# Curve keys and graph weights in one block, and fewer, larger transfers of keys and coordinates

## What was changed

The two stages become one function and one block. The keys' tensors, which were allotted apart, are now slices of `perm`, a tensor of the graph stage; the digits' table `tab` starts at its beginning and so lies over the coordinates' tensors, for which its memset to 1.0 now waits until the quantised coordinates are stored. The weights' loads are issued behind the coordinates'. DVE does layer 0's weights after the coordinates are quantised, the first half of layer 1's after the keys are computed, and the second half after the table is made. All seven tensors that must be zero are zeroed by POOL. The scratch tensors in memory get another order of axes, with which coordinates are read back in 1 transfer, keys written in 2 and read in 2, where 16, 32 and 2 were. Statements that moved unchanged are cut.

```diff
-def curve_keys(nc, g, d):
+def keys_and_weights(nc, g, d, w):
...
+    room, scratch, at = flat(w.perm).bitcast(F32), flat(w.values), [0]
+
+    def sb(parts, shape, dt, start=None):
+        words = int(np.prod(shape)) // (2 if dt is BF16 else 1)
+        if start is None:
+            start, at[0] = at[0], at[0] + words
+        t = room[0:parts, start:start + words]
+        if dt is not F32:
+            t = t.bitcast(dt)
+        if len(shape) == 1:
+            return t
+        sizes = dict(zip("abc", shape))
+        return t.rearrange(f"p ({' '.join(sizes)}) -> p {' '.join(sizes)}", **sizes)
...
-        co = sb("co", [B, 3, DIM], F32)
...
-        tab = sb("ktab", [LAT * METHODS, RK_ROWS, 4, DIM], BF16)
+        co, fl, gt = (sb(B, [3, DIM], F32) for _ in range(3))
+        qi = sb(B, [3, DIM], I32)
+        tab = sb(LAT * METHODS, [RK_ROWS, 4, DIM], BF16, start=0)
+        rows = sb(LAT * METHODS, [2, DIM], I32)
+        digit = sb(LAT * METHODS, [5, DIM], I32)
+        lo, hi = (sb(B, [3], F32) for _ in range(2))
+        small = sb(B, [12, 3], F32)
+        q = sb(P, [3, NC8], I32)
+        nidx = sb(P, [NC8], I32)
+        X, S = (sb(P, [3, METHODS, NC8], I32) for _ in range(2))
+        M, N, T = (sb(P, [2, NC8], I32) for _ in range(3))
+        K, KH, KL = (sb(P, [METHODS, NC8], I32) for _ in range(3))
+        lin = [scratch[0:64, 1024 * l:1024 * (l + 1)] for l in range(2)]
+        conv = [scratch[0:64, 2048 + P * l:2048 + P * (l + 1)] for l in range(2)]
+        bias = [scratch[0:64, 2304 + l:2305 + l] for l in range(2)]
+        ones = scratch[0:1, 2560:2560 + P]
+        size = [HEADS * NCH * o for o in OUTS]
+        cf, nf = ([scratch[:, first + size[0] * l:first + size[0] * l + size[l]] for l in range(2)]
+                  for first in (2688, 2688 + sum(size)))
+        zeroed = (w.x16, w.apart, w.raw, w.sorted, w.centre, w.centre16, w.full)
...
             @block.sync
-                sp.dma_start(co[:, :, :], d.coords).then_inc(s.loaded, 16)
-                sp.dma_start(nidx[:, :], d.nidx).then_inc(s.loaded, 16)
+                sp.dma_start(co, d.coords).then_inc(s.loaded, 16)
+                sp.dma_start(nidx, d.nidx).then_inc(s.loaded, 16)
+                for l in range(2):
+                    sp.dma_start(lin[l], d.all[f"lin{l}"]).then_inc(s.given, 16)
+                    sp.dma_start(conv[l], d.all[f"conv{l}"]).then_inc(s.given, 16)
+                    sp.dma_start(bias[l], d.all[f"lbias{l}"]).then_inc(s.given, 16)
+                sp.dma_start(w.w3a[:, :, :], d.w3a).then_inc(s.given, 16)
+                sp.dma_start(w.w3b[:, :, :], d.w3b).then_inc(s.given, 16)
+                sp.dma_start(w.quarters[:, :], d.quarters).then_inc(s.given, 16)
+                sp.dma_start(w.w3c[:, :, :], d.w3c).then_inc(s.given, 16)
                 sp.wait_ge(s.quantised, 1)
-                sp.dma_start(d.q_scratch, qi[:, :, :]).then_inc(s.stored, 16)
+                sp.dma_start(d.q_scratch.rearrange("c b n -> b c n"), qi).then_inc(s.stored, 16)
                 sp.wait_ge(s.stored, 16)
-                for b in range(B):
-                    sp.dma_start(q[b * N8:(b + 1) * N8, :, :],
-                                 d.q_scratch[b].rearrange("c (a n) -> a c n", a=N8)).then_inc(s.reloaded, 16)
+                sp.dma_start(q, d.q_scratch.rearrange("c b (a n) -> (b a) c n", a=N8)).then_inc(s.reloaded, 16)
                 sp.wait_ge(s.keyed, 1)
-                for b in range(B):
-                    sp.dma_start(d.keys_hi[b].rearrange("m (a n) -> a m n", a=N8),
-                                 KH[b * N8:(b + 1) * N8, :, :]).then_inc(s.written, 16)
-                    sp.dma_start(d.keys_lo[b].rearrange("m (a n) -> a m n", a=N8),
-                                 KL[b * N8:(b + 1) * N8, :, :]).then_inc(s.written, 16)
-                sp.wait_ge(s.written, 32 * B)
-                sp.dma_start(rows[:, 0, :], d.keys_hi.rearrange("b m n -> (b m) n")).then_inc(s.back, 16)
-                sp.dma_start(rows[:, 1, :], d.keys_lo.rearrange("b m n -> (b m) n")).then_inc(s.back, 16)
+                sp.dma_start(d.keys_hi.rearrange("m b (a n) -> (b a) m n", a=N8), KH).then_inc(s.written, 16)
+                sp.dma_start(d.keys_lo.rearrange("m b (a n) -> (b a) m n", a=N8), KL).then_inc(s.written, 16)
+                sp.wait_ge(s.written, 32)
+                sp.dma_start(rows[:, 0, :], d.keys_hi.rearrange("m b n -> (m b) n")).then_inc(s.back, 16)
+                sp.dma_start(rows[:, 1, :], d.keys_lo.rearrange("m b n -> (m b) n")).then_inc(s.back, 16)
                 sp.wait_ge(s.tabled, 1)
-                sp.dma_start(d.ranktab, tab[:, :, :, :].rearrange("p k t n -> p (k t n)").bitcast(F32)).then_inc(s.kept, 16)
+                sp.dma_start(d.ranktab, flat(tab).bitcast(F32)).then_inc(s.kept, 16)
                 sp.wait_ge(s.kept, 16)

             @block.gpsimd
+                for t in zeroed:
+                    pool.memset(flat(t), 0.0).then_inc(s.zeroed, 1)
+                pool.memset(w.half[:, :], -0.5)
+
+                pool.wait_ge(s.quantised, 1)
+                pool.wait_ge(s.stored, 16)
                 pool.memset(flat(tab), 1.0).then_inc(s.ones, 1)
+
+            @block.tensor
+            def _(pe):
+                pe.wait_ge(s.given, 16 * 10)
+                for l in range(2):
+                    for n in range(2 * HEADS):
+                        pe.matmul(g.ps[:, l, n * OUTS[l]:(n + 1) * OUTS[l]], lin[l][:, P * n:P * (n + 1)],
+                                  conv[l][:, 0:OUTS[l]], start=True, stop=True)
+                    ins = pe.matmul(g.ps[:, 2 + l, 0:1], conv[l], bias[l], start=True, stop=True)
+                ins.then_inc(s.multiplied, 1)
+                for l in range(2):
+                    pe.wait_ge(s.largest, l + 1)
+                    pe.transpose(g.ps[0:1, 4, 0:P], w.scale[:, l:l + 1], g.ident[:, :]).then_inc(s.turned, 1)
+                    pe.wait_ge(s.range, l + 1)
+                    pe.matmul(g.ps[:, 5, 0:1], ones, w.top[:, :], start=True, stop=True).then_inc(s.spread, 1)

             @block.vector
+                def spread_weights(l):
+                    o, products = OUTS[l], [g.ps[:, l, half * HEADS * OUTS[l]:] for half in range(2)]
+                    link(dve.tensor_copy(w.bias[:, l:l + 1], g.ps[:, 2 + l, 0:1]))
+                    for product, whole in zip(products, (cf[l], nf[l])):
+                        link(dve.tensor_tensor(custom(whole, 0, [[NCH * o, HEADS], [o, NCH], [1, o]]),
+                                               custom(product, 0, [[o, HEADS], [0, NCH], [1, o]]),
+                                               custom(w.quarters[:, :], 0, [[0, HEADS], [1, NCH], [0, o]]), ALU.mult))
+                    whole, parts = cf[l], w.wcen[l]
+                    for p in range(3):
+                        link(dve.tensor_copy(flat(parts[:, p]), whole))
+                        if p < 2:
+                            link(dve.tensor_tensor(whole, whole, flat(parts[:, p]), ALU.subtract))
+                    whole = nf[l]
+                    link(dve.tensor_reduce(w.dev[:, 0, 0:1], whole, AX.X, ALU.max))
+                    link(dve.tensor_reduce(w.dev[:, 0, 1:2], whole, AX.X, ALU.min))
+                    link(dve.tensor_scalar(w.dev[:, 1, 1:2], w.dev[:, 0, 1:2], -1.0, 1e-30, ALU.mult, ALU.max))
+                    dve.tensor_tensor(w.scale[:, l:l + 1], w.dev[:, 0, 0:1], w.dev[:, 1, 1:2],
+                                      ALU.max).then_inc(s.largest, 1)
+
+                def scale_weights(l):
+                    whole, parts = nf[l], w.wnei[l]
+                    dve.wait_ge(s.turned, l + 1)
+                    dve.tensor_reduce(w.top[:, :], g.ps[0:1, 4, 0:P], AX.X, ALU.max).then_inc(s.range, 1)
+                    dve.wait_ge(s.spread, l + 1)
+                    link(dve.tensor_copy(w.scale[:, l:l + 1], g.ps[:, 5, 0:1]))
+                    link(dve.reciprocal(w.dev[:, 0, 0:1], w.scale[:, l:l + 1]))
+                    link(dve.tensor_scalar(whole, whole, w.dev[:, 0, 0:1], None, ALU.mult))
+                    link(dve.tensor_copy(flat(parts[:, 0]), whole))
+                    link(dve.tensor_tensor(flat(parts[:, 1]), whole, flat(parts[:, 0]), ALU.subtract))
+
                 dve.wait_ge(s.loaded, 32)
...
                 dve.tensor_copy(qi[:, :, :], fl[:, :, :]).then_inc(s.quantised, 1)
-                dve.wait_ge(s.reloaded, 16 * B)
+                link(dve.memset(ones, 1.0))
+                dve.wait_ge(s.multiplied, 1)
+                spread_weights(0)
+                scale_weights(0)
+                dve.wait_ge(s.reloaded, 16)
...
                 dve.tensor_tensor(KL[:, :, :], KL[:, :, :],
                                   nidx[:, None, :].broadcast_to([P, METHODS, NC8]), ALU.bitwise_or).then_inc(s.keyed, 1)
 
+                spread_weights(1)
                 dve.wait_ge(s.back, 32)
...
                 dve.tensor_scalar(tab[:, 3:6, 3, :], digit[:, 2:5, :], -1.0, None, ALU.mult).then_inc(s.tabled, 1)
```

(61 more changed lines are left out.)

## What the kernel has to compute

```python
def _quantize(coords, num_bits=10):                 # coords: 16 x 512 points x 3
    cmin, cmax = coords.min(axis=1, keepdims=True), coords.max(axis=1, keepdims=True)
    scale = (2 ** num_bits - 1) / (cmax - cmin + 1e-06)
    return jnp.clip(jnp.floor((coords - cmin) * scale), 0, 2 ** num_bits - 1).astype(jnp.int32)

q = _quantize(coords)
qt = q[..., jnp.array([1, 0, 2])]
keys = [_morton_key(q), _morton_key(qt), _hilbert_key(q), _hilbert_key(qt)]
inds_sorted = [jnp.argsort(kk, axis=1) for kk in keys]
...
# in each of the two graph layers, on features gathered by these orders
fused = out @ W_lin.T + b_lin                       # 256 -> 64
h = jnp.einsum('oc,bnkc->bonk', W_conv, fused...)   # 64 -> 32, 64 -> 64
```

## Baseline

| | before |
|---|---|
| median of 3 runs | 3447.2 us (3439.23 to 3448.38) |
| the profiled execution's own time | 3445.61 us |
| its span, first to last instruction | 3443.8 us |
| mean granted TensorE clock | 0.873 |
| busy: PE, DVE, ACT, POOL | 2780.6, 2401.7, 1656.5, 1591.3 us |
| curve keys, first to next stage's first instruction | 20.88 to 147.63 us |
| graph weights, the same | 147.63 to 188.30 us |

### One profiled run, no edit

How to read it: one execution, slowest core, us unless ns; L and a number is a source line. 1 busy time by engine, 2 the same in 40 slices (tenths; PEclk the granted TensorE clock), 3 DMA queues, 4 the chain that set the end, 5 groups by cost and what they waited for, 6 DMA issues and landing times. The chain is left out here.

```text
span 3443.8 us, 96883 instructions
## 1 busy us (share of the span) xinstructions
PE 2780.6 (81%) x40096; PEld 1677.2 (49%) x40096; DVE 2401.7 (70%) x5131; ACT 1656.5 (48%) x3654; POOL 1591.3 (46%) x2040
## 2 busy tenths in 40 slices
PE   0168988888888988678846889999999999988556
PEld 0024566545655566556633335555555555543333
DVE  6557888878887788997844746777777777762452
ACT  0046666666666665456622435555555555541210
POOL 1028466856577465953301405555556555530000
PEclk9997789878887788888868899999999999999656
DMA  0101111111111111111102110000000000002000
GB/s 25 33 17 44 41 38 38 39 44 38 34 42 40 39 34 37 40 46 36 35 19 113 49 37 28 28 16 16 27 15 16 27 16 16 15 3 98 13 0 32
DMA packets 65324, 113.86 MB, mean 33 GB/s; under 512 B 21003, under 2 KB 28815, under 8 KB 61238
## 3 DMA queue, kind: packets, MB, share of 16 engines
q1 hardware_dynamic: 64886, 107.66, 11.1%
HBM read 50.08 MB, written 6.13 MB: 16 GB/s over the span
## 5 line engine op out<-in xcount | busy, mean ns | idle before, releaser
L706 POOL TENSOR_TENSOR a_x<-a_sorted,a_centre 128x240 f16<-128x240 f32 (+1 forms) x768 | 436.9, 598 | 441.3 <-PE ps L990 428.3
L801 ACT COPY a_values<-ps 128x512 f32<-128x512 f32 (+2 forms) x528 | 281.3, 574 | 243.7 <-PE ps L990 242.8
L990 PE MATMUL ps<-a_wnei,a_x 128*32 128x128 f16 (+1 forms) x11008 | 319.9, 269 | 63.8 <-ACT a_values L801 59.8
L1830 POOL TENSOR_SCALAR at_pr<-at_pr,at_sum 128x544 f32<-128x544 f32 x128 | 210.2, 1642 | 334.3 <-DVE at_sum L2029 334.3
L1007 PE MATMUL ps<-a_fullT,a_values 128*32 128x32 f32 (+1 forms) x11008 | 296.3, 231 | 73.7 <-DVE a_fullT L1112 69.9
L471 POOL TENSOR_SCALAR a_perm<-g_targets,a_rank 128x512 bf16<-128x512 f16 x224 | 353.2, 1585 | 0.1
L1007 PEld LDWEIGHTS ps<-a_fullT,a_values 128*32 128x32 f32 (+1 forms) x11008 | 275.2, 146 | 127.3 <-DVE a_fullT L1112 80.6
L990 PEld LDWEIGHTS ps<-a_wnei,a_x 128*32 128x32 f16 x11008 | 237.7, 107 | 110.4 <-ACT a_values L801 87.7
L818 ACT ACTIVATE a_full<-a_e,g_own 128x320 f32<-128x320 f32 (+1 forms) x576 | 266.5, 531 | 26.9 <-DVE a_e L1103 24.1
L1112 DVE STREAM_TRANSPOSE a_fullT<-a_full 128x1024 f32<-128x1024 f32 x192 | 217.8, 1134 | 27.4 <-ACT a_full L818 21.1
L1090 DVE TENSOR_REDUCE a_e<-ps 128x160 f32<-128x480 f32 (+1 forms) x352 | 211.2, 636 | 26.6 <-PE ps L973 23.2
(11 more groups left out here) (480 smaller groups left out, 7251.5 us busy)
## 6 DMA issues: line engine op xcount, KB each, us to landing
a_apart<-a_x SPq DMA_DIRECT2D x768, 64.0 KB, 2.0
g_xn<-in_ctxT SPq DMA_DIRECT2D x16, 1024.0 KB, 4.8
pl_wq<-in_wq SPq DMA_DIRECT2D x8, 1024.0 KB, 6.1
po_wo<-in_wo SPq DMA_DIRECT2D x8, 1024.0 KB, 4.9
e_wb<-in_e_wb SPq DMA_DIRECT2D x2, 1024.0 KB
ca_wk<-in_wk SPq DMA_DIRECT2D x1, 2048.0 KB, 11.6
ca_wv<-in_wv SPq DMA_DIRECT2D x1, 2048.0 KB, 17.1
scratch_v_lat<-pl_vout SPq DMA_DIRECT2D x8, 256.0 KB, 2.4
```

The source lines that it names most:

```text
L706: ins = pool.tensor_tensor(custom(x16, HD * U_MAX * h, [[HD, nu], [KNN, 3], [1, KNN]]), custom(window, F_COLS * h + at, [[3, nu], [1, 3], ...
L801: act.copy(w.values[:, q % 3, us[0] * cols:(us[-1] + 1) * cols], g.ps[:, 4 + i % 2, 0:len(us) * cols]).then_inc(s.vkept, 1)
L990: ins = pe.matmul(g.ps[HD * h:HD * (h + 1), 4 + i % 2, at:at + cols], w.x16[:, q % 2, h, u, :], w.wnei[l][:, part, h, :], start=(part == 0 ...
L1830: pool.tensor_scalar(t.pr[:, j % 2, :], t.pr[:, j % 2, :], t.sum[:, j % 2, 1:2], None, ALU.mult).then_inc(s.prob, 1)
```

## Measured

The edit saved 0.99% of the run time.

| | before | after |
|---|---|---|
| median | 3447.79 us of 4 runs (3439.23 to 3454.16) | 3415.77 us of 4 runs (3411.05 to 3417.79) |
| profiled execution, its span | 3445.61, 3443.8 us | 3416.45, 3414.7 us |
| ratio after / before | | 0.9901 (0.9883 to 0.9919) |
| mean granted clock | 0.873 | 0.848 |
| first transfer of the ranks' stage | 188.30 us | 152.74 us |

What follows compares the result with a forecast made beforehand. Up to the ranks' first use, one serial chain of DVE and its transfers was taken to bound the kernel. Savings of -44.6 us, +9.8 for the memset and +1 for zeroing summed to -34: 3413 us, range 3399 to 3424.

Steps and rivals of the forecast that it cites:

- The weights' block of 40.7 us: Graph weights' block, 147.6 to 188.3 us, leaves the serial chain, its loads and matmuls passing under the keys: -40.7 us.
- Layer 0's vector work: DVE work of 10.0 us on layer 0's weights goes into the 8.9 us wait for the coordinates: +1.1 us.
- The first half of layer 1's work: DVE work of 10.3 us goes into the 15.3 us wait for the keys, which becomes 10.3 us: -5.0 us.
- The estimate that the keys come back in about 8 us: Wait for the keys: with 2 issues in place of 32, which took 11 of the 15.3 us, about 8 us.
- POOL's memset holds DVE for 9.8 us: GpSimd's 10.33 us table memset, from about 45.7 us, runs across layer 0's weight casts and stalls DVE: +9.8 us.
- POOL's zeroing at the start: Zeroing of tensors on GpSimd at the start may hold the quantising: 0 to +3 us, +1 taken.
- The sum at the next stage: All terms together, gains and GpSimd's costs, taken off the chain before the ranks' first use: -34 us.
- The rival for a slower run: Granted clock, 0.873, falls by 0.015; over PE's 2781 busy us costs 48 us, giving 3461 us; slower given 0.02.

## Review

### Why the prediction was right

**The main cause.** Forecast were 3413 us, measured 3415.8. The weights' block of 40.7 us stood in a serial chain, from the first coordinates to the ranks, in which DVE and its transfers take turns. In one block its loads and matmuls run under the quantising, layer 0's vector work lies in the wait for the coordinates, 10 us of layer 1's in the wait for the keys, 4 us under the store of the table, and the next stage starts at 152.74 instead of 188.30 us. With the blocks joined and the old transfers kept, it started at 158.67 us (29.6 us earlier) and the kernel took 3422.1 us; with the new transfers in the two separate blocks, at 174.12 us (14.2 us earlier) and 3433.7 us; against 3448.0 us before and 3415.8 with both. The joining carries most of it.

**The weights' block of 40.7 us comes off the chain: right**, less what its vector work costs where it now stands.

**Layer 0's vector work, 10.0 us, goes into the wait of 8.9 us for the coordinates and so costs 1.1 us: right.** With the ones written by ACT, and so without POOL's memset beside it, that work and DVE's own 0.17 us memset ahead of it took from 43.73 to 53.68 us, 9.95 us, where 8.92 of waiting stood.

**The first half of layer 1's work, 10.3 us, goes into the wait of 15.3 us for the keys, which gains 5.0 us: right.** The digits began 10.1 us after the end of the last key operation (125.36 to 135.46 us), with no wait. The estimate that the keys come back in about 8 us was too long: it was 5.74 us with only the transfers changed. It made no difference, as the 10.1 us of work hid either. With the old transfers in the joined block the same wait left 5.87 us idle. So the new transfers are worth 14.2 us where nothing else fills the waits and 5.9 us where the vector work does; the forecast took each wait once, and rightly didn't add the two.

**POOL's memset holds DVE for 9.8 us: right.** A cast of 128x512 took 10.01 us instead of 0.43, 9.6 us lost, and ended within 0.3 us of the memset. With the same ones written by ACT in 10.44 us it took 0.43 us, and the kernel 3405.6 us. The kernel before also shows what isn't held. This operation, with two inputs in SBUF (the on-chip memory), ran wholly inside POOL's memset of 20.88 to 31.21 us, right ahead of the TENSOR_SCALAR that took 4.00 us:

```profile
27.05 0.15 DVE L236 TENSOR_TENSOR c_hi<-c_hi,c_lo 16x3 f32<-16x3 f32 x1
```

The Trainium skill (SBUF — State Buffer, Who interferes with whom) says that the two engines share a pair of ports as an exclusive lock for the whole instruction, that casts, copies and TENSOR_SCALAR can need it, and that an instruction with two inputs in SBUF contends only with a POOL instruction that reads. The trace agrees: 10.01 against 0.43 us for the cast, 0.15 us for the other, as the same TENSOR_TENSOR form takes with no memset beside it.

**POOL's zeroing at the start holds the quantising by 0 to 3 us, 1 assumed: inside the range, the assumed size not borne out.** It now takes the place of the table's memset there: the quantising ended at 43.27 us in the changed kernel, in place of 43.42. Several of the small TENSOR_SCALAR of 48 values waited for one or another memset (2.23, 0.95, 0.70 and 0.52 us), but before one of them had waited 4.00 us.

**The sum at the next stage was 34 us; measured there, 35.6, and 32.0 in the medians.** The 1.6 us more are in the main the 1 us that the zeroing didn't cost and 0.2 us each in layer 1's first half and in the memset's stall. The 3.6 us less (6.5 in the two profiled executions alone) were lost again behind the change, so that the forecast time came as near as it did in part because two misses offset each other. In the traces the changed kernel is 32.6 us ahead when the graph layers end (ACT's first square root behind them) and 29.1 us ahead at the last layer norm:

```profile
1768.15 0.30 ACT L155 ACTIVATE ln_root<-ln_mv,g_eps 128x4 f32<-128x4 f32 x1 [1.54 <-DVE ln_mv L143]
...
L155 ACT ACTIVATE ln_root<-ln_mv,g_eps x6: 297/297/298, 14.8 to 3375.5; 128x4 f32<-128x4 f32 x6
```

```profile
1735.60 0.30 ACT L155 ACTIVATE ln_root<-ln_mv,g_eps 128x4 f32<-128x4 f32 x1 [1.54 <-DVE ln_mv L143]
...
L155 ACT ACTIVATE ln_root<-ln_mv,g_eps x6: 297/298/299, 14.8 to 3346.4; 128x4 f32<-128x4 f32 x6
```

The first fence is the kernel before, the second the changed one. The code of that stretch is the same but for the place in memory from which each row of the table is read. The first 3.0 us can't be put down to anything: from the first transfer of the ranks to that square root the five traces took 1576.7 to 1586.0 us, with no order by block or transfers. Most of the other 3.5 us, 2.8, lies in one later stage, from the third of these square roots to the fourth. It took 55.3 to 55.4 us in all three kernels with the joined block and 52.5 and 52.7 us in the two with separate blocks. Its first 32 matmuls, with the window over them (granted clock third from the end; 1.00 is the level of 2.4 GHz, 0.50 that of 1.2), in the kernel before and in the changed one:

```profile
1813.14 5.37 PE L1407 MATMUL ps<-e_wa,g_xnT 128*128 128x136 f32 x32 [9.24 <-DMA e_lb<-in_e_lb]
...
1813.14:1818.65 5.51, 5.37 (x32) 5.17 (x32) 0.00 (x0) 0.00 (x0) 0.00 (x0) 0.74 0.00 0
```

```profile
1780.98 6.92 PE L1395 MATMUL ps<-e_wa,g_xnT 128*128 128x136 f32 x32 [9.72 <-DMA e_lb<-in_e_lb]
...
1780.98:1788.04 7.06, 6.92 (x32) 6.72 (x32) 0.00 (x0) 0.00 (x0) 0.00 (x0) 0.57 0.00 0
```

PE had idled for 9.2 and 9.7 us ahead of them, and with the joined block the granted clock rose later within the stage: the same 32 matmuls took 6.4 to 6.9 us in the three kernels that have it, 5.4 and 5.5 us in the two others. Between the two traces shown these matmuls are 1.6 us of the 2.8, the eight that follow 0.8 (5.58 against 4.78 us) and the longer wait for the load 0.5. Why the clock rises later there no run shows.

**The rival for a slower run, a mean clock lower by 0.015 over PE's busy time, which would cost 48 us: the mean fell by more, 0.873 to 0.848, and the time didn't rise.** The mean says little here. In the 16 runs of the kernel before it lay at 0.841 to 0.850 in six and at 0.871 to 0.878 in ten, with a median time of 3448.0 us in either group. So the fall between the two profiled executions isn't the work of the change. It also isn't in stretches that it slows. Busy time by stretch in the kernel before (first fence) and in that with the joined block and the old transfers (second fence); the second line of each is the 128 matmuls of the first ranks:

```profile
20.00:90.00 70.00, 0.00 (x0) 0.00 (x0) 52.31 (x156) 0.25 (x1) 10.33 (x1) 1.00 0.03 5
191.60:223.90 32.30, 32.25 (x128) 11.05 (x128) 26.11 (x94) 26.33 (x84) 0.00 (x0) 1.00 0.03 8
```

```profile
20.00:90.00 70.00, 8.79 (x39) 8.33 (x39) 61.00 (x140) 0.00 (x0) 23.28 (x9) 0.52 0.07 16
162.10:194.10 32.00, 31.99 (x128) 11.12 (x128) 26.12 (x94) 26.33 (x84) 0.00 (x0) 0.50 0.02 8
```

At a shown clock of 1.00 those matmuls took 32.25 us, at 0.50, 31.99 us. About 170 us shown at 0.50 instead of 1.00 make 85 / 3415 = 0.025 of the mean, about all of its fall. The joined block isn't what sets the value: these first stretches are shown at 0.50 to 0.52 also with separate blocks and new transfers, and at 1.00 with the joined block and the ones from ACT. The rival took a mean over the span for a statement on the stretches where PE is what the kernel waits for. What a lower clock is seen to have cost is the 2.4 us of matmuls above.

### What to carry to other kernels

Before a block is moved off a chain, list the waits of the chain with their lengths and put its pieces into them; the gain is the block's length less what doesn't fit, and pieces that fill the same wait as a faster transfer don't add to it. When work moves beside another engine's long instruction, look for signs that the two exclude each other: here one 4.00 us operation on 48 values announced a loss of 9.6 us elsewhere. Such an instruction is better placed on an engine that doesn't hold the working one up: here, ones from ACT instead of POOL brought the next stage forward by another 9.1 us. And a clock averaged over the span is worth comparing only beside its spread over runs of one and the same kernel.

### What the runs showed of the hardware

The granted clock of the first 200 us was shown as 1.00 in one trace and 0.50 in another with no difference in the durations of the 128 matmuls there (32.25 and 31.99 us): there it must not be read as a speed. Further on it was one: at a granted clock of 0.57 instead of 0.74 the same 32 matmuls took 6.92 instead of 5.37 us. A MEMSET on POOL of 10.33 us held a cast on DVE for 9.6 us, while the same bytes written by ACT in 10.44 us didn't hold it. From the first issue of a key write to the first read behind it, 2 transfers of 128 KB took 2.6 us and 32 of 8 KB took 12.0 us, in pieces of 256 bytes both times: the issues, one every 0.34 us, were the cost.
